# Local attention in query blocks of 64 with 128 keys each, in one stage of a two-layer transformer kernel

## What was changed

The attention of a tile is cut into two blocks of 64 queries, each with 128 keys (its own 64 and the 64 before it).

- Scores: for each head two matmuls with 64 query columns as weights, which write to partitions 0 to 63 and 64 to 127 of one bank; 128 keys each. `kT1` is laid out in halves so that the keys come in the order that the lower and the upper block need. The first tile keeps one full matmul a head. The mask matmul is gone.
- Maximum: for each head one `tensor_tensor_reduce` on DVE, which adds the mask (`win_mask`, built once by three small copies, or a slice of `maskw`), negates, writes the scores to SBUF (`pr1`) and gives their minimum. ScalarE's exponentials read and write `pr1`, 128 columns a head.
- One transpose a head for the probabilities, and one PSUM bank to copy. Weighting (`weigh`) again uses two 64-wide matmuls a head, now with the probabilities as weights, so that queries lie on partitions; the output is not yet normalised.
- DVE multiplies this output by gate over sum (one product of 512 columns out of PSUM), four PE transposes turn it, and ScalarE copies it. So the pipeline is one step deeper: step `i` weights unit `i-2`, turns the output of unit `i-3` and projects two passes later.
- The lower block needs the values of two half tiles one above the other: `v_mix(t)`, made by POOL in `v_halves`, six copies of 64 partitions by 1024 for each batch, within `norms`.
- The first unit's maximum moves from the end of `c_in` to the first step of `c_core`, behind `d_logits` on DVE. The two memsets and PE's wait for them are gone.

The diff, cut to its core (where only old lines go, they are left out; they are in the functions printed above):

```diff
--- before.py
+++ after.py
-        kT1 = ar(o, 4096).rearrange("p (h n) -> p h n", h=H1); o += 4096
-        v1 = ar(o, 4096).rearrange("p (t n) -> p t n", t=NT); o += 4096
+        kT1 = ar(o, 4096).rearrange("p (h g t n) -> p h g t n", h=H1, g=2, t=NT); o += 4096
+        kseg = kT1.rearrange("p h g t n -> p h (g t) n")
+        v1 = ar(o, 7168).rearrange("p (t n) -> p t n", t=2 * NT - 1); o += 7168
...
-        pr1 = ar(o, 2048).rearrange("p (i h n) -> p i h n", i=2, h=4); o += 2048
-        pT1 = ar(o, 2048).rearrange("p (i h k n) -> p i h k n", i=2, h=4, k=2); o += 2048
+        pr1 = ar(o, 1024).rearrange("p (i h n) -> p i h n", i=2, h=4); o += 1024
         assert o <= AR
+        pT1 = qn[:, 0, :].rearrange("p (i h n) -> p i h n", i=2, h=4)
+        o1 = sq[:, 0, :].rearrange("p (i n) -> p i n", i=2)
+        def v_tile(t):
+            return v1[:, 2 * t, :]
+        def v_mix(t):
+            return v1[:, 2 * t - 1, :]
...
+        win_mask = sb("win_mask", [P, P], BF16)
...
+        win_first = maskw[:, WIN:WIN + P]
...
-            pool.wait_ge(s["b_x"], 1 + TILES)
-            for i in range(2):
-                gp.memset(pr1[:, i, :, 0:WIN], 0.0).then_inc(s["preset"], 1)
+            def v_halves(b, t, u):
+                done = 6 * b + max(2 * t - 1, 0)
+                pool.wait_ge(s["c_rk"], 2 * NT * b + u + 1)
+                pool.wait_ge(s["c_ve"], NT * b + t + 1)
+                if t >= 1:
+                    pool.wait_ge(s["c_vm"], done)
+                    pool.sem_inc(s["settled"], 1)
+                    gp.tensor_copy(v_mix(t)[0:WIN], v_tile(t)[0:WIN]).then_inc(s["c_vm"], 1)
+                    pool.wait_ge(s["c_vm"], done + 1)
+                pool.sem_inc(s["settled"], 1)
+                if t < NT - 1:
+                    gp.tensor_copy(v_mix(t + 1)[WIN:P], v_tile(t)[WIN:P]).then_inc(s["c_vm"], 1)
...
+                    if u % 2 == 1 and u >= 3:
+                        v_halves(b, u // 2 - 1, u)
+                v_halves(b, NT - 1, 2 * NT - 1)
...
+                        dst, src = kT1[:, :, :, t, :], src.rearrange("p h (g n) -> p h g n", g=2)
+                    ac.activation(dst, src, ACT.Copy, scale=sc[:, 0:1]).then_inc(s["c_qe"], 1)
...
+                    if 3 <= i < 2 * NT + 3:
+                        w = i - 3
+                        act.wait_ge(s["c_oT"], u0 + w + 1)
+                        ac.copy(oT1[:, (w // 2) % 2, 4 * (w % 2):4 * (w % 2) + 4, :].rearrange("p h n -> p (h n)"),
+                                ps[:, 6, :]).then_inc(s["c_oe"], 1)
                     if i < 2 * NT:
...
+                        act.wait_ge(s["c_mx"], u0 + i + 1)
                         for hh in range(4):
-                            ac.activation(pr1[:, i % 2, hh, c0:], sc4[:, hh, c0:], ACT.Exp,
-                                          bias=nmax1[:, i % 2, hh:hh + 1],
-                                          accum_out=rsum1[:, i % 2, hh:hh + 1]).then_inc(s["c_e"], 1)
+                            last = ac.activation(pr1[:, i % 2, hh, :], pr1[:, i % 2, hh, :], ACT.Exp,
+                                                 bias=nmax1[:, i % 2, hh:hh + 1], scale=-1.0,
+                                                 accum_out=rsum1[:, i % 2, hh:hh + 1])
+                        last.then_inc(s["c_e"], 1)
...
+            def window_masks():
...
+            def masked_max(b, i):
+                mask = win_first if i < 2 else win_mask
                 dve.wait_ge(s["c_s"], 2 * NT * b + i + 1)
-                v.reduce_max(nmax1[:, i % 2, :],
-                             banks(2 * (i % 2)).rearrange("p (h n) -> p h n", h=4)[:, :, c0:], AX_X,
-                             negate=True).then_inc(s["c_mx"], 1)
+                dve.sem_inc(s["settled"], 1)
+                for hh in range(4):
+                    last = v.tensor_tensor_reduce(pr1[:, i % 2, hh, :], ps[:, i % 2, hh * P:(hh + 1) * P], mask[:, :], -1.0,
+                                                  3e38, ALU.add, ALU.min, nmax1[:, i % 2, hh:hh + 1])
+                last.then_inc(s["c_mx"], 1)
...
-                max1(b, 0)
...
+                u0 = 2 * NT * b
+                for i in range(2 * NT + 4):
+                    w = i - 2
+                    if 0 <= w < 2 * NT:
+                        dve.wait_ge(s["c_pT"], u0 + w + 1)
+                        v.tensor_copy(pT1[:, w % 2, :, :].rearrange("p h n -> p (h n)"), ps[:, 4 + w % 2, :])\
+                            .then_inc(s["c_pTe"], 1)
                         t, hg = w // 2, w % 2
-                        w0c = P if t == 0 else WIN
-                        dve.wait_ge(s["c_e"], 8 * NT * b + 4 * w + 4)
                         v.reciprocal(rinv1[:, w % 2, :], rsum1[:, w % 2, :]).then_inc(s["c_ri"], 1)
...
+                        dve.wait_ge(s["c_ri"], 2 * u0 + 2 * w + 1)
+                        v.tensor_tensor(rinv1[:, w % 2, :], rinv1[:, w % 2, :],
+                                        g1[:, t * H1 + 4 * hg:t * H1 + 4 * hg + 4], ALU.mult).then_inc(s["c_ri"], 1)
+                    if i < 2 * NT:
+                        masked_max(b, i)
+                    if 0 <= w < 2 * NT:
+                        dve.wait_ge(s["c_ri"], 2 * u0 + 2 * w + 2)
+                        dve.wait_ge(s["c_o"], u0 + w + 1)
+                        v.tensor_tensor(o1[:, w % 2, :].rearrange("p (h n) -> p h n", h=4),
+                                        ps[:, 2 + w % 2, :].rearrange("p (h n) -> p h n", h=4),
+                                        rinv1[:, w % 2, :].unsqueeze(2).to_broadcast([P, 4, P]), ALU.mult)\
+                            .then_inc(s["c_on"], 1)
+                    if i >= 5 and i % 2 == 1:
+                        t = (i - 5) // 2
                         dve.wait_ge(s["c_w"], NT * b + t + 1)
                         x_update(b, NT * b + t, ps[:, 7, 0:E], G1 + 2 * b, s["c_tmp"], s["c_x"], t % 2, NT * b + t)
...
+            window_masks()
             h_lower(0)
             c_in(0)
...
-            pe.wait_ge(s["preset"], 5)
...
-                c0 = P if t == 0 else WIN
-                sc4 = banks(2 * (i % 2)).rearrange("p (h n) -> p h n", h=4)
                 for hh in range(4):
                     h = 4 * hg + hh
-                    mm(sc4[:, hh, c0:], qT1[:, h, t * P:(t + 1) * P], kT1[:, h, t * P - (P - c0):(t + 1) * P],
-                       start=True, stop=False)
-                    last = mm(sc4[:, hh, c0:], identb[:, :], maskw[:, c0 - WIN:], start=False, stop=True)
+                    at = slice(hh * P, (hh + 1) * P)
+                    if t == 0:
+                        last = mm(ps[:, i % 2, at], qT1[:, h, 0:P], kseg[:, h, 0:NT + 1:NT, :], start=True, stop=True)
+                    else:
+                        mm(ps[0:WIN, i % 2, at], qT1[:, h, t * P:t * P + WIN], kseg[:, h, t:t + NT:NT - 1, :],
+                           start=True, stop=True)
+                        last = mm(ps[WIN:P, i % 2, at], qT1[:, h, t * P + WIN:(t + 1) * P],
+                                  kseg[:, h, t:t + NT + 1:NT, :], start=True, stop=True)
                 last.then_inc(s["c_s"], 1)
+            def turned(src, bank):
+                for hh in range(4):
+                    last = tr(ps[:, bank, hh * P:(hh + 1) * P], src[:, hh, :], ident[:, :])
+                return last
...
+            def weigh(b, w):
+                t, hg = w // 2, w % 2
+                bank = 2 + w % 2
+                for hh in range(4):
+                    h = 4 * hg + hh
+                    at = slice(hh * P, (hh + 1) * P)
+                    if t == 0:
+                        last = mm(ps[:, bank, at], pT1[:, w % 2, hh, :], v_tile(0)[:, h * P:(h + 1) * P],
+                                  start=True, stop=True)
+                    else:
+                        mm(ps[0:WIN, bank, at], pT1[:, w % 2, hh, 0:WIN], v_mix(t)[:, h * P:(h + 1) * P],
+                           start=True, stop=True)
+                        last = mm(ps[WIN:P, bank, at], pT1[:, w % 2, hh, WIN:P], v_tile(t)[:, h * P:(h + 1) * P],
+                                  start=True, stop=True)
+                last.then_inc(s["c_o"], 1)
             def c_core(b, more):
-                for i in range(1, 2 * NT + 3):
+                u0 = 2 * NT * b
+                for i in range(1, 2 * NT + 4):
                     if i < 2 * NT:
                         if i == 1:
-                            pe.wait_ge(s["c_qe"], 2 * NT * b + 2 * NT)
-                        if i >= 2:
-                            pe.wait_ge(s["c_e"], 8 * NT * b + 4 * (i - 1))
+                            pe.wait_ge(s["c_qe"], u0 + 2 * NT)
+                        else:
+                            pe.wait_ge(s["c_mx"], u0 + i - 1)
                         scores(b, i)
...
+                    if 2 <= i < 2 * NT + 2:
                         w = i - 2
-                        t, hg = w // 2, w % 2
-                        k0 = 1 if t == 0 else 0
-                        pe.wait_ge(s["c_pTe"], 2 * NT * b + w + 1)
```

(66 more changed lines are left out.)

54 lines of the change are left out of this document (14 added, 40 removed).

## The computation

```
B=4, N=512, D=256, H=8, DH=128, W=64, SCALE=8
q = l2norm(q) * q_scale;  k = l2norm(k) * k_scale
kw, vw = look_around(kb), look_around(vb)        # 128 keys for each block of 64 queries
dist = pos[:, :, None] - posk[:, None, :]
mask = (posk[:, None, :] >= 0) & (dist >= 0) & (dist <= W)
sim = einsum('bhnid,bhnjd->bhnij', qb * SCALE, kw)
sim = where(mask, sim, finfo.min)
attn = softmax(sim, axis=-1)
o = einsum('bhnij,bhnjd->bhnid', attn, vw).reshape(b, H, n, DH)
o = o * sigmoid(x @ Wg.T + bg)[..., None]
return o.reshape(b, n, H * DH) @ Wo.T
```

## Where the time went without the edit

| | before |
|---|---|
| runs | 1186.94, 1190.06 and 1191.94 us, median 1190.06 |
| span of the profiled execution | 1188.5 us (no other time is listed for it; the span lies 1.6 us under the median) |
| PE busy | 1052.2 us, 89% of the span |
| PE weight loads | 746.0 us, 63% (beside the matmuls) |
| DVE busy | 602.0 us, 51% |
| ACT busy | 379.6 us, 32% |
| POOL busy | 164.9 us, 14% |
| chain that ended last | PE 70%, DVE 16%, ACT 7% of the span |
| mean granted TensorE clock | 0.949 of full speed |

### One profiled run, no edit

One profiled execution on the slowest core, in us unless ns is written; L12 is line 12 of the kernel. 1 busy time (PEld: TensorE's weight loads), 2 busy tenths in 40 slices (PEclk: granted clock), 3 DMA queues, 4 the chain that ended last, 5 costly groups with the idle time before them and its releaser, 6 DMA issues.

```text
span 1188.5 us, 16234 instructions
## 1 busy us (share of the span) xinstructions
PE 1052.2 (89%) x5747; PEld 746.0 (63%) x5748; DVE 602.0 (51%) x1273; ACT 379.6 (32%) x683; POOL 164.9 (14%) x147
## 2 busy tenths in 40 slices
PE   4988899889888986989899999999999999999990
PEld 3754566456655653757787787877778665566660
DVE  4466555466636553345665564665556344222234
ACT  2235412531352133334433533543353121111110
POOL 4022200020011000002102201300310005000015
PEclk9969999989998999889999999999999999999995
DMA  5950720090009001220000000000030562111104
GB/s 181 166 170 30 80 28 2 1 105 1 1 10 97 1 2 46 97 80 1 1 2 1 18 0 0 0 18 0 0 124 1 189 236 71 31 49 44 44 28 149
DMA packets 44803, 62.44 MB, mean 53 GB/s; under 512 B 7159, under 2 KB 37751, under 8 KB 44375
## 3 DMA queue, kind: packets, MB, share of 16 engines
q1 hardware_dynamic: 42126, 54.73, 20.0%
q0 software_dynamic: 2640, 7.21, 1.9%
HBM read 37.33 MB, written 11.81 MB: 41 GB/s over the span
## 4 chain that ended last, share of the span: by engine, by line
PE 70%; DVE 16%; ACT 7%; issue 4%; POOL 1%; DMA 1%; DVEq 0%; POOLq 0%; ACTq 0%; SPq 0%
PE ps L1230 13%; PE ps L1506 8%; PE ps L1243 7%; PE ps L1666 7%; PE ps L1579 5%; PE ps L1301 3%; PE ps L1683 3%; PE ps L1571 3%; DVE arena L860 3%; PE ps L1320 3%; PE ps L1271 2%; ACT arena L667 2%; DVE xhat L759 2%; PE ps L1344 2%; DVE ssq L972 2%
## 5 line engine op out<-in xcount | busy, mean ns | idle before, releaser
L860 DVE TENSOR_REDUCE arena<-ps 128x1 f32<-128x512 f32 (+3 forms) x256 | 119.9, 489 | 51.8 <-PE ps L1303 45.8
L1506 PE MATMUL ps<-arena_parts,gates_bc_parts 128*128 128x512 f32 x384 | 109.9, 408 | 4.3 <-DVE arena L981 3.7
L557 ACT ACTIVATE arena<-ps 128x1280 f32<-128x1280 f32 x64 | 77.5, 1236 | 97.4 <-PE ps L1346 97.4
L1301 PE MATMUL ps<-arena 99*128 99x512 bf16 (+3 forms) x256 | 82.3, 331 | 15.9 <-DVE arena L860 12.6
L764 DVE SCALAR_TENSOR_TENSOR utmp<-ps,gates_bc 128x256 f32<-128x256 f32 x64 | 27.0, 422 | 133.4 <-PE ps L1579 72.2
L1230 PE MATMUL ps<-arena_parts,gates_bc_parts 128*128 128x512 f32 x256 | 90.0, 442 | 0.8 <-ACT arena_parts L514 0.7
L467 POOL TENSOR_TENSOR rnorm<-ssq,minus_half 128x8 f32<-128x8 f32 x32 | 52.7, 1648 | 241.2 <-DVE ssq L975 241.2
L1506 PEld LDWEIGHTS ps<-arena_parts,gates_bc_parts 128*128 128x128 f32 x384 | 69.5, 189 | 24.5 <-DVE arena L981 9.3
L1666 PE MATMUL ps<-arena,gates_bc 128*128 x184 | 82.9, 593 | 0.5 <-ACT gates_bc L713 0.5
L667 ACT ACTIVATE arena<-ps,nmax 128x192 f32<-128x192 f32 (+1 forms) x128 | 50.3, 404 | 93.7 <-DVE nmax L959 93.7
L1344 PE MATMUL ps<-arena 102*128 102x512 bf16 (+3 forms) x256 | 66.3, 305 | 5.2 <-ACT arena L557 2.9
(11 more groups left out here) (184 smaller groups left out, 1986.2 us busy)
## 6 DMA issues: line engine op xcount, KB each, us to landing
arena<-arena SPq DMA_DIRECT2D x96, 128.0 KB, 6.8
arena<-in_gu SPq DMA_DIRECT2D x8, 1024.0 KB, 13.9
WA<-in_dn SPq DMA_DIRECT2D x8, 512.0 KB, 12.2
routed_rows<-arena SPq DMA_DIRECT2D x23, 128.0 KB, 1.9
gates_bc<-routed_rows SPq DMA_DIRECT2D x23, 128.0 KB, 2.0
routed_out<-gates_bc POOLq DMA_DIRECT2D x23, 128.0 KB, 2.0
x_all<-in_x SPq DMA_DIRECT2D x4, 512.0 KB, 13.3
arena<-in_wkv SPq DMA_DIRECT2D x1, 2048.0 KB
```

Of the source, the lines that this page charges most:

```text
L557: ac.activation(probs[:, h % 8, :], banks(3 * (h % 2), 3)[:, 0:KM], ACT.Exp, scale=float(D0) ** -0.5).then_inc(s["a_exp"], 1)
L860: v.reduce_max(rowmax[:, h:h + 1, qt], ps[:, banks_of[u % len(banks_of)], 0:(qt + 1) * P], AX_X)\
L1301: mm(ps[:, bank, 0:(qt + 1) * P], qst[0:MAX_ROW, h, qt * P:(qt + 1) * P], kst[0:MAX_ROW, h, 0:(qt + 1) * P], start=True, stop=False)
L1506: last = mm(ps[:, bank + half, :], h[:, c, t * P:(t + 1) * P], w[:, c, col + half * 512:col + half * 512 + 512], start=(i == 0), stop=(i = ...
```

## Expected

PE was taken to set the pace. Gains of 24.2 us in `c_core` and 0.7 for memsets, minus 3 for POOL's copies, gave 22 off a 1188.5 span, 1166.5; with 1.6 for the median, 1168, range 1148 to 1187.

## On the chip

Change in run time: -2.7%.

The changed kernel takes 1156.73 us (median of 4 runs, 1156.18 to 1158.64), the kernel before 1189.72 beside it: a ratio of 0.9731, 95% interval 0.9704 to 0.9758. The forecast was 1168 with 1148 to 1187, so the gain is 33 us where 22 were expected. The profiled execution has a span of 1154.5, which is 34.0 less than the 1188.5 of before.

What follows compares the result with a forecast made beforehand.

Steps and rivals of the forecast that it cites:

- Rival 1: Scores and weighting of six passes a batch: halves run one after the other, 32 us, so 1200; chance 0.07.
- The pair: Two passes with their projection in `c_core`: 9.3 of work and 1.15 of waits, 10.45 us for 12.72.
- Masked maximum: DVE's operation per head, absent from the trace: taken as 0.32 us between 0.21 and 0.49, 1.28 for four.
- rival 5: Better: maxima at 0.21 and no contention, 22 + 10.5 + 3, so 1155 or less; chance 0.08.
- The start: Batch 1's `c_core`, first scores to end of first projection: 20.3 us, first transposes starting at 3.65.
- half clock: Behind PE's start wait, grown to 2.7 us, it would stretch 2.2 of work: 1.5 taken off.
- Rival 4: Clock: PE may stay at the lower level through the start steps, 5 more a batch, 20, 1188; chance 0.06.
- Batch 0: Its `c_core` has no logits ahead of its maximum: 6.7 us less, against 5.0 for batches 1 and 2.
- The last batch: Its `c_core` lacks layer norm, `c_turn` and `c_gates`, so DVE answers sooner: 7.5 us less.
- GpSimd: POOL's 24 value copies hold DVE in `c_in` of the three later batches: 1 us a batch, 3 taken off.
- The memsets: PE's 2.59 us wait ends with them: 0.7 us credited for removing them, bounds 0 and 2.59.
- The first tile: In each batch's first tile the mask goes and four transposes come: nothing to gain.

Runs made afterwards that it cites:

- halves in series: Changed kernel with both halves of scores and of weighting on all 128 queries, so none run side by side: 1188.74 us, ratio 1.0009 to the kernel before.
- doubled maxima: Changed kernel with every masked maximum made twice on VectorE, the first into a spare buffer: 1166.63 us, ratio 0.9831 to the kernel before.
- five unread matmuls: Changed kernel with five matmuls that nothing reads in PE's wait ahead of a batch's first transposes: 1154.81 us, ratio 0.9703 to the kernel before.
- early maximum: Changed kernel with each batch's first masked maximum back at the end of `c_in`, ahead of the logits: 1147.01 us, ratio 0.9668 to the kernel before.

## Looking back

### Why the prediction was right, and where its sizes were off

**The mechanism.** Halves side by side, as forecast: in a pass without waits, from 675.90 on, scores take 0.98 (to 676.88), weighting 1.02 (to 677.90) and eight transposes 1.02 (to 678.92), which is 3.02 for the 2.92 of the prediction. The round of layer 0 was the right evidence. Rival 1 put the price of halves in series at 32; it is 32.0 by medians, 30.2 in `c_core`.

**The pair** is 10.21 for 10.45. Its first wait is 0.69 for 0.83. The second (0.32) is gone, but only just: 0.84 more of maxima makes the pair 0.75 longer.

**Masked maximum: the term of the sum that was mis-sized.** 0.32 was taken, 0.21 is measured, the lower bound. The Trainium skill (VectorE: DVE Perf Modes, "Two Vector instructions with no wait between them") has such an operation as two instructions; the trace agrees, and shows the second at 0.08 inside the first of the next. I let ScalarE's read, which delays its successor, speak for VectorE's. By the doubled maxima this term is worth 6 us, and rival 5 put too much (10.5) on it, as it counted every round of the start as path.

**The start.** 20.3 to the end of the first projection at full clock; the kernel with five unread matmuls has 15.61 + 3.46 = 19.1. For half clock 1.5 was taken off; it costs 2.3. These two errors nearly cancel in batches 1 and 2, which is luck: 21.8 against 21.4 to the end of the first projection, 5.0 forecast and 5.61 measured for the stretch. Rival 4 named the right place but not the size; it did not decide.

**Batch 0.** 6.7 forecast, 9.39 measured. The prediction said that no logits stand ahead of its maximum, but credited 0.2 for that. In truth its first transposes start 1.61 behind the first scores, where I had 3.65 for batch 1, and the early maximum gives batches 1 and 2 the same `c_core`, 44.4. **The last batch** gained 8.51 for 7.5.

**GpSimd: the second mis-sized term.** 3 us were taken off for copies that hold VectorE in `c_in`; the kernel without copies shows none. The 8.77 of the earlier trace rows is real, but its kind of meeting does not occur here: the copies are 1.0 to 1.3 us, and what ran beside them was normalisation out of PSUM and products that had begun before a copy. The rule of the Trainium skill that I cited for it (SBUF — State Buffer, "Who interferes with whom") fits the 8.77, and by it the later one waits: at 647.62 that is the copy of 647.92, and GpSimd's time is not waited for. For the 0.13 in which the product meets the end of the copy before it, it shows no loss.

**Small ones.** The memsets: 0.62 for 0.7. The first tile: "nothing to gain" was wrong by 0.4 in each of the three later batches, which `c_in` got back: the scores at its end (L1492 with the mask) took 1.37 and now take 1.00.

So the 34.0 of the spans are 29.1 in `c_core` (24.2 forecast), 1.0 in `c_in` (minus 3), 0.6 for the memsets (0.7), 3.1 from the clock of layer 0, which no step of the prediction holds and no edit made, and 0.1 behind.

**Rival 5.** Both its conditions hold, maxima at 0.21 and no contention, and its 1155 lies nearer to 1156.73 than the 1168 of the forecast. The result also lies at the lower edge of the forecast's own range, 1156 to 1180. Yet rival 5's sum is no more shown than the forecast's 22: its 35.5 stands against the 30.9 that the change is worth in these two executions, mainly as its term for the maxima is 4 too large, and that the spans differ by 34.0, nearer to it, is luck of layer 0's clock.

### What to carry to other kernels

Two matmuls of half the width cost one only where PE is what is waited for: the pairing of the weighting paid in full, that of the scores about half, in part because PE then waited for VectorE's copy. When a change shortens the bounding engine's pass, look again at what stands ahead of each answer in the other queues; moving a maximum, a layer norm and a residual update, with no arithmetic saved, was worth another 26 us. And a wait of 2 us on PE costs more than itself, for what follows may run at half clock.

### What the runs showed of the hardware

- An accumulating operation of VectorE on 128x128 out of PSUM, followed by another, costs 0.21 from start to start though its rows print 0.29 and 0.08.
- 2.25 us of waiting on PE were followed by five microseconds at a granted clock of 0.54; waits of 0.99 and 0.69 in the kernel with the early maximum were not, and 2.2 us of unread matmuls in place of the wait kept 1.00. The length of the wait alone does not tell: in the kernel before, 0.68 followed a wait of 1.19, while in the kernel after a wait of 1.26 ahead of the weighting at 696.84 was followed by 1.00.
- Going from full-width to half-width matmuls and back costs little: of scores, weighting and eight transposes in a pass (3.02), 8 x 0.109 = 0.87 each is work, and the other 0.4 is all that two changes can have cost.
